# Fetching a stage's weights during the normalisation in front of it

**Profiler page.** One profiled execution on the slowest core, in us unless ns is written; L12 is line 12 of the kernel. 1 busy time (PEld: TensorE's weight loads), 2 busy tenths in 40 slices (PEclk: granted clock), 3 DMA queues, 4 the chain that ended last, 5 costly groups with the idle time before them and its releaser, 6 DMA issues. The chain is left out here.

```text
span 2997.7 us, 33170 instructions
## 1 busy us (share of the span) xinstructions
PE 2346.0 (78%) x11041; PEld 1599.6 (53%) x11043; DVE 2185.8 (73%) x3384; ACT 1407.7 (47%) x2646; POOL 1096.2 (37%) x593
## 2 busy tenths in 40 slices
PE   0677777667777549997889695899996589889599
PEld 0355355345355426664457374577774467633365
DVE  5698897699799565556664856688885668769566
ACT  2675764477566212222533433477763257520232
POOL 2199397079489301110144262000002300036176
PEclk9799799789799769998899897799998789989699
DMA  4131122113122026563000000122110021000021
GB/s 130 65 111 73 58 107 78 63 59 113 58 85 99 28 61 142 134 144 71 18 11 18 0 0 17 68 72 77 64 50 6 22 75 61 16 19 13 26 78 67
DMA packets 50915, 183.97 MB, mean 61 GB/s; under 512 B 11636, under 2 KB 24776, under 8 KB 33736
## 3 DMA queue, kind: packets, MB, share of 16 engines
q1 hardware_dynamic: 50248, 180.98, 19.4%
q0 software_dynamic: 512, 1.05, 0.1%
HBM read 177.55 MB, written 4.46 MB: 61 GB/s over the span
## 5 line engine op out<-in xcount | busy, mean ns | idle before, releaser
L478 ACT ACTIVATE m1x_R<-m1x_ph,m1s_W 128x512 f32<-128x512 f32 x256 | 176.4, 689 | 107.0 <-PE m1x_ph L293 106.2
L517 DVE TENSOR_TENSOR m1x_HS<-m1x_R,m1x_HS 128x512 fp32r<-128x512 f32 x256 | 175.8, 692 | 67.8 <-ACT m1x_HS L485 63.5
L1322 POOL TENSOR_TENSOR t2x_KM<-t2x_KT,t2x_HM 128x2048 f32<-128x2048 f32 x8 | 28.8, 3605 | 432.5 <-ACT t2x_KT L1395 414.3
L1673 POOL TENSOR_TENSOR t3xs_QH<-t3xs_HS,t3xa_Q 128x512 f32<-128x512 f32 x64 | 81.1, 1267 | 286.8 <-DVE t3xs_HS L1657 286.8
L814 DVE TENSOR_TENSOR m0x_T<-m0x_S,m0x_pb 128x512 f32<-128x512 f32 x128 | 88.1, 688 | 130.8 <-PE m0x_pb L293 130.7
L800 ACT ACTIVATE m0x_S<-m0x_pa 128x512 f32<-128x512 f32 x128 | 76.5, 598 | 214.0 <-PE m0x_pa L293 214.0
L2215 POOL TENSOR_TENSOR t0x0fs_HC<-t0x0fs_HS,t0x0f_CB 128x2048 f32<-128x2048 f32 (+1 forms) x33 | 144.6, 4403 | 22.3 <-DVE t0x0fs_HS L2195 22.1
L2215 POOL TENSOR_TENSOR t0x0bs_HC<-t0x0bs_HS,t0x0b_CB 128x2048 f32<-128x2048 f32 (+1 forms) x33 | 144.8, 4407 | 21.5 <-DVE t0x0bs_HS L2195 21.5
L2215 POOL TENSOR_TENSOR t0x1bs_HC<-t0x1bs_HS,t0x1b_CB 128x2048 f32<-128x2048 f32 (+1 forms) x33 | 144.8, 4407 | 21.3 <-DVE t0x1bs_HS L2195 21.3
L2215 POOL TENSOR_TENSOR t0x1fs_HC<-t0x1fs_HS,t0x1f_CB 128x2048 f32<-128x2048 f32 (+1 forms) x33 | 144.6, 4402 | 21.1 <-DVE t0x1fs_HS L2195 21.1
L779 PE MATMUL m0x_acc<-m0x_HF,m0s_W 128*128 128x512 f32 x256 | 131.3, 594 | 3.9 <-DVE m0x_HF L823 3.9
(11 more groups left out here) (937 smaller groups left out, 7353.3 us busy)
## 6 DMA issues: line engine op xcount, KB each, us to landing
m0x_GS<-m_gate_rows SPq DMA_DIRECT2D x64, 512.0 KB, 6.5
t0x0f_CB<-t0x0f_c_rows SPq DMA_DIRECT2D x16, 1024.0 KB, 4.7
t0x0b_CB<-t0x0b_c_rows SPq DMA_DIRECT2D x16, 1024.0 KB, 4.7
t0x1f_CB<-t0x1f_c_rows SPq DMA_DIRECT2D x16, 1024.0 KB, 4.6
t0x1b_CB<-t0x1b_c_rows SPq DMA_DIRECT2D x16, 1024.0 KB, 4.7
m1x_GS<-m_gate_rows SPq DMA_DIRECT2D x16, 1024.0 KB, 4.7
m1s_W<-in_L_w SPq DMA_DIRECT2D x16, 514.0 KB, 3.5
m2x_GS<-m_gate_rows SPq DMA_DIRECT2D x8, 1024.0 KB, 4.7
```

Of the source, the lines that this page charges most:

```text
L478: a.activation(R[:, s % 4, :], ph[s % 4][:, :], ACT.Relu, bias=W[:, e % RAW, weights.cut + c:weights.cut + c + 1]).then_inc(relu_ready, 1)
L517: v.tensor_tensor(HS[:, s % 4, 1, :], R[:, s % 4, :], HS[:, s % 4, 0, :].bitcast(F32), ALU.subtract).then_inc(low_made, 1)
L1322: nc.gpsimd.tensor_tensor(KM[:, i % 2, :, :], keys, spread(HM[:, :], W), ALU.mult).then_inc(km_made, 1)
L1673: nc.gpsimd.tensor_tensor(QH[:, s % 4, :], HS[:, s % 4, :], Q[:, c], ALU.mult).then_inc(read, 1)
```

**Timings so far.**

| what | value |
|---|---|
| measured, median of 3 (lowest to highest) | 3004.36 us (2999.48 to 3004.77) |
| the profiled execution | 2999.51 us, span 2997.7 us |
| busy, share of the span | PE 78%, DVE 73%, ACT 47%, POOL 37%, DMA queue 1 19.4% |
| first fetch issued after the normalisation: m0, m1, m2, m3 routers | 1038.75, 1868.50, 2388.29, 2810.66 us |
| the same: t1 projection, t2 attention, t3 recurrence | 1402.20, 2285.61, 2619.91 us |
| output bias issued, then its first matmul: m1 | 1895.16, 1896.72 us |
| output bias issued, then its first matmul: m2 | 2410.02, 2411.41 us |
| output bias issued: m3 | 2833.84 us |
| issue of one fetch on SyncE, most of them | 0.33 to 0.43 us |

**Task.**

```python
h = tok(x)
h = h + bidirectional_mamba(_layernorm(h))         # t0
h = h + grouped_experts(_layernorm(h))             # m0: router over 64 experts
h = h + chunked_mamba2(_layernorm(h))              # t1: h @ pre_w + pre_b first
h = h + relu_experts(_layernorm(h), 16, top 4)     # m1
h = h + attention(_layernorm(h))                   # t2
h = h + relu_experts(_layernorm(h), 8, top 1)      # m2
h = h + gated_recurrence(_layernorm(h))            # t3
h = h + quick_gelu_experts(_layernorm(h), 8, top 2)  # m3

# the start of an expert stage, and its end
logits = x_flat @ router_w + router_b
top_vals, top_idx = top_k(logits, K)
...
out = out + gate_e * (act(x_flat @ w1[e] + b1[e]) @ w2[e] + b2[e])
```

**Change tried.**

`normalise` takes a function that issues fetches on SyncE while the other engines normalise. The tiles and semaphores of these fetches move out of the blocks that used to issue them into the stage around both. In the expert stages these are the router's weight and bias, the output biases (not in m0) and the first experts' weights; in t1 the projection's weight, bias and scales and two masks, while the weights of the next part (`load_front`) are still issued after it; in t2 all eight tiles; in t3 all seven. What is waited for, and by whom, is the same.

```diff
-def normalise(nc, name, H, XT, ident, XN=None, eps=1e-5, known=None):
+def normalise(nc, name, H, XT, ident, XN=None, eps=1e-5, known=None, preload=None):
...
         with nc.Block() as block:
+            @block.sync
+            def _(sp):
+                if preload is not None:
+                    preload(sp)
+
...
+class Router:
+    def __init__(self, st, w, b, E):
+        self.w, self.b = w, b
+        self.wr = st.sb("wr", [P, E])
+        self.br = st.sb("br", [P, E])
+        self.loaded = st.sem("router_loaded")
+
+    def load(self, sp):
+        sp.dma_start(self.wr[:, :], self.w[:, :]).then_inc(self.loaded, 16)
+        sp.dma_start(self.br[:, :], self.b.partition_broadcast(P)).then_inc(self.loaded, 16)
...
 # route_softmax and route_grouped
-                sp.dma_start(wr[:, :], w_router[:, :]).then_inc(loaded, 16)
-                sp.dma_start(br[:, :], b_router.partition_broadcast(P)).then_inc(loaded, 16)
-                weights.start_loads(sp)
...
 # relu_experts and quick_experts
-                sp.dma_start(B2[:, :], b2[:, :]).then_inc(bias_loaded, 16)
                 sp.wait_ge(stored, 16 * GROUPS)
...
 # attend
-                for tile, src in ((WK, wk), (WQ, wq), (WV, wv), (WO, wo), (HM, head_mask), (LM, lane_mask)):
-                    sp.dma_start(tile[:, :], src).then_inc(loaded, 16)
-                sp.dma_start(GB[:, 0, :], gamma.partition_broadcast(P)).then_inc(loaded, 16)
-                sp.dma_start(GB[:, 1, :], beta.partition_broadcast(P)).then_inc(loaded, 16)
                 sp.wait_ge(loaded, 128)
...
 # mamba2_layer
+            def preload(sp):
+                sp.dma_start(WP[:, :], w["pre_w"]).then_inc(loaded, 16)
+                sp.dma_start(PB[:, :], w["pre_b"].partition_broadcast(P)).then_inc(loaded, 16)
+                sp.dma_start(GB[:, 0, :], w["pre_ln_g"]).then_inc(loaded, 16)
+                sp.dma_start(GB[:, 1, :], w["pre_ln_b"]).then_inc(loaded, 16)
+                sp.dma_start(cc["blocks"][:, :], consts["c_blocks"]).then_inc(loaded, 16)
+                sp.dma_start(cc["own"][:, :], consts["c_own"]).then_inc(loaded, 16)
+
+            normalise(nc, name + "n", H, XT, ident, XN, preload=preload)
...
 # relu_layer; m0 (without the bias) and m3 alike
+                def preload(sp):
+                    router.load(sp)
+                    bias.load(sp)
+                    weights.start_loads(sp)
+
+                normalise(nc, name + "n", H, XT, ident, preload=preload)
```

More of the change, by code:

```diff
@@ L178, in _, with __init__, load, route_softmax @@
                                             turned[:, g, :].rearrange("p (t c) -> p t c", c=P), ALU.add)
-def route_softmax(nc, name, XT, XR, ident, iota, w_router, b_router, E, K, gateF, gate_rows, stored, weights, bias):
+class Router:
[7 more added lines that the diff above has]
+        sp.dma_start(self.br[:, :], self.b.partition_broadcast(P)).then_inc(self.loaded, 16)
+class OutBias:
+    def __init__(self, st, source, E):
+        self.source = source
+        self.tile = st.sb("B2", [E, P])
+        self.loaded = st.sem("bias_loaded")
+    def load(self, sp):
+        sp.dma_start(self.tile[:, :], self.source[:, :]).then_inc(self.loaded, 16)
+def route_softmax(nc, name, XT, XR, ident, iota, router, E, K, gateF, gate_rows, stored, weights, bias):
     with Stage(nc, name) as st:
-        wr = st.sb("wr", [P, E])
-        br = st.sb("br", [P, E])
+        wr, br, loaded = router.wr, router.br, router.loaded
         logits = st.sb("logits", [P, TILES, E])
@@ L199, in route_softmax @@
         turned = st.ps("turned", [P, GROUPS, GROUP])
-        loaded = st.sem("loaded")
         x_rounded = st.sem("x_rounded")
@@ L387, in relu_experts @@
     with Stage(nc, name) as st:
-        B2 = st.sb("B2", [E, P])
+        B2, bias_loaded = b2.tile, b2.loaded
         R = st.sb("R", [P, 4, GROUP])
@@ L394, in relu_experts @@
         py = [st.ps(f"py{i}", [P, GROUP]) for i in range(2)]
-        bias_loaded = st.sem("bias_loaded")
         w_loaded, w_high, w_split = weights.loaded, weights.high_made, weights.split_made
@@ L561, in quick_experts @@
     with Stage(nc, name) as st:
-        B2 = st.sb("B2", [8, P])
+        B2, bias_loaded = b2.tile, b2.loaded
         GS = st.sb("GS", [P, 2, T])
@@ L834, in _, with route_grouped @@
                     v.tensor_tensor(H[:, t, :], H[:, t, :], out[:, :].rearrange("p (t c) -> p t c", c=P), ALU.add)
-def route_grouped(nc, name, XT, XR, ident, iota, earlier, w_router, b_router, GT_rows, gate_rows, stored, weights):
+def route_grouped(nc, name, XT, XR, ident, iota, earlier, router, GT_rows, gate_rows, stored, weights):
     E, NG, K, CAP = 64, 8, 8, 256
@@ L1236, in _, with __init__, load, attend @@
                     pool.wait_ge(gathered[g], 16 * GT)
-def attend(nc, name, H, XT, XN, ident, wq, wk, wv, wo, gamma, beta, head_mask, lane_mask):
+class AttentionWeights:
+    def __init__(self, st, wq, wk, wv, wo, gamma, beta, head_mask, lane_mask):
+        tiles = [st.sb(n, [P, P]) for n in ("WQ", "WK", "WV", "WO")]
+        self.WQ, self.WK, self.WV, self.WO = tiles
+        self.GB = st.sb("GB", [P, 2, P])
+        self.HM = st.sb("HM", [P, 8])
+        self.LM = st.sb("LM", [P, P // 2])
+        self.sources = ((self.WK, wk), (self.WQ, wq), (self.WV, wv), (self.WO, wo), (self.HM, head_mask), (self.LM, lane_mask))
+        self.scales = (gamma, beta)
+        self.loaded = st.sem("attention_loaded")
+    def load(self, sp):
+        for tile, src in self.sources:
+            sp.dma_start(tile[:, :], src).then_inc(self.loaded, 16)
+        for n in range(2):
+            sp.dma_start(self.GB[:, n, :], self.scales[n].partition_broadcast(P)).then_inc(self.loaded, 16)
+def attend(nc, name, H, XT, XN, ident, weights):
     NH, HD = 8, 16
@@ L1249, in attend @@
     with Stage(nc, name) as st:
[L1250 to L1256, removed]
+        WQ, WK, WV, WO, GB, HM, LM = (weights.WQ, weights.WK, weights.WV, weights.WO, weights.GB, weights.HM, weights.LM)
+        loaded = weights.loaded
         KT = st.sb("KT", [P, T])
@@ L1464, in attend, with __init__, load, gated_recurrence @@
         layer_norm(nc, name + "l", Y, TILES, P, GB, 1e-5, H)
-def gated_recurrence(nc, name, H, XT, ident, w):
+class RecurrenceWeights:
+    def __init__(self, st, w):
+        self.WO, self.WG, self.WK, self.WQ = (st.sb(n, [P, P]) for n in ("WO", "WG", "WK", "WQ"))
+        self.W1 = st.sb("W1", [P, 16])
+        self.W2 = st.sb("W2", [16, P])
+        self.B = st.sb("B", [P, 2])
+        self.w = w
+        self.mid_loaded = st.sem("mid_loaded")
+        self.loaded = st.sem("recurrence_loaded")
+    def load(self, sp):
+        w = self.w
+        for tile, src in ((self.W1, w["Wgk1"]), (self.W2, w["Wgk2"])):
+            sp.dma_start(tile[:, :], src).then_inc(self.mid_loaded, 16)
+        sp.dma_start(self.B[:, 0:1], w["bgk2"]).then_inc(self.mid_loaded, 16)
+        for tile, src in ((self.WK, w["Wk"]), (self.WQ, w["Wq"]), (self.WO, w["Wo"]), (self.WG, w["Wg"])):
+            sp.dma_start(tile[:, :], src).then_inc(self.loaded, 16)
+def gated_recurrence(nc, name, H, XT, ident, w, weights):
     NH, HK, HV, VI = 4, 16, 32, 16
@@ L1477, in gated_recurrence @@
         OV = st.sb("OV", [P, T])
-        WO = st.sb("WO", [P, P])
-        WG = st.sb("WG", [P, P])
+        WO, WG, WK, WQ, W1, W2, B = (weights.WO, weights.WG, weights.WK, weights.WQ, weights.W1, weights.W2, weights.B)
+        loaded, mid_loaded = weights.loaded, weights.mid_loaded
         with Stage(nc, name + "a") as sa:
@@ L1483, in gated_recurrence @@
             DEC = sa.sb("DEC", [P, T])
-            loaded = sa.sem("loaded")
             with Stage(nc, name + "g") as sg:
[L1486 to L1490, removed]
                 MID = sg.sb("MID", [16, T])
@@ L1496, in gated_recurrence @@
                 pB = sg.ps("pB", [P, T])
-                mid_loaded = sg.sem("mid_loaded")
                 mid_made = sg.sem("mid_made")
@@ L1512, in gated_recurrence @@
                 with nc.Block() as block:
[L1513 to L1519, removed]
                     @block.tensor
@@ L2798, in mamba2_layer @@
             XN = sp_.sb("XN", [P, TILES, P])
-            normalise(nc, name + "n", H, XT, ident, XN)
             WP = sp_.sb("WP", [P, 256])
@@ L2802, in mamba2_layer @@
             GB = sp_.sb("GB", [P, 2, 2])
+            loaded = sp_.sem("loaded")
+            def preload(sp):
[6 more added lines that the diff above has]
+            normalise(nc, name + "n", H, XT, ident, XN, preload=preload)
             PRE = sp_.sb("PRE", [P, TILES, 256])
@@ L2807, in mamba2_layer @@
             pp = sp_.ps("pp", [P, TILES, 256])
-            loaded = sp_.sem("loaded")
             made = sp_.sem("made")
@@ L2821, in _ @@
                 def _(sp):
[L2822 to L2827, removed]
                     load_front(sp, front, w, 0)
@@ L3016, in relu_layer @@
         def relu_layer(name, E, K, wr, br, w12, b2):
```

(44 more changed lines are left out.)

**Outcome.** New time over old: 0.988, so faster.

With the change the kernel takes 2967.28 us (median of 4 runs, 2966.76 to 2967.63), against 3004.19 us before: ratio 0.988, 95% interval 0.9863 to 0.9898, so 30.6 to 41.2 us faster. The forecast was 2972 us, 2963 to 2981.

The account below looks back on a forecast made before the run. The prediction took seven places to be bound by a serial start, TensorE idle until SyncE's last fetch landed. Removing waits of 13.8 + 14.6 + 4.4 = 32.8 us, less about 1 us, takes 3004.4 to 2972 us, range 2963 to 2981.

Parts of the forecast that it names:

- The sum of the waits: At seven block starts, time from first fetch issue to first matmul, plus output-bias waits: 13.8 + 14.6 + 4.4 = 32.8 us.
- the token mixers: Fetch waits removed at the starts of t1, t2 and t3: chunked projection 5.1, attention 6.6, recurrence 3.0, together 14.6 us.
- the 1 us that it set off for barriers: Deduction of about 1 us for barriers from the 32.8 us sum of gains.
- output biases: First matmul held by the output-bias fetch in three expert stages: 1.45, 1.56 and 1.39 us, 4.4 us in all.
- a shorter pause may let the clock help: A shorter TensorE pause may let the clock rise earlier; given no term of its own, allowed for in the low end.
- The wait goes and no new one replaces it: At all seven places, fetches fit into the normalisation of about ten microseconds, so their wait vanishes without a new one.
- the forecast of 13.8: Fetch waits ahead of the four routers vanish: 3.8 + 3.2 + 3.4 + 3.4 = 13.8 us.
- the early fetch of the first experts' weights: In the expert stages, claimed to save nothing, because GpSimd's splits end well before the experts begin.
- way to slower: Expert loops, about 1,000 us, lose 4% of TensorE clock: 3012 us; chance of slower by over 0.2%: 0.02.

**Why the prediction was right in its sum, and what it did not see.**

The main cause of the gain is that TensorE no longer waits for fetches that were issued only when the normalisation had ended. At all seven places, the starts of the routers of the four expert stages (m0 to m3) and of the three token mixers t1, t2 and t3, its idle time in front of the first product fell to 0.93 us, from 3.9 to 7.5. With the same tiles in the same places, but every fetch issued late again, the kernel was as slow as before (2996.8 against 2996.1 us beside it); with all of them early it was 33.7 us faster than the same runs, and 36.9 us in the first measurement.

**The sum of the waits held.** At the seven places TensorE's idle time fell by 28.1 us together, where the forecast took 13.8 + 14.6 = 28.4 us off for the routers and the token mixers. Of the 1 us that it set off for barriers (the meetings of all engines) no more than these 0.3 us shows, and no run shows the term itself. Forecast were 18.2 us in the four expert stages (13.8 for the routers, 4.4 for output biases) and 14.6 in the token mixers, 32.8 in all, less 1 us for barriers. Between the two traces, the way from a normalisation's first transpose to the first product of the experts shrank by 4.9, 5.0, 3.6 and 4.2 us, 17.7 in all. The stages of the three mixers kept 3.0 + 6.2 + 3.9 = 13.1 us, and with their fetches alone early the kernel was 13.4 us faster. That makes 30.8; the other 1.6 of the 32.4 us came in the experts' loops. The time, 2967.3 us, is 4.7 us below the 2972 forecast (the sum as written gives 2972.6) and inside its range; the execution profiled before was itself 4.7 us below the median before (2999.5 against 3004.2), and against it the gain is 31.9 us, as summed. What the slower executions before did differently no trace shows.

**That a shorter pause may let the clock help was said only in passing, as a reason for the low end.** It is a term of its own, which the sum put at nothing: the 32 matmuls of a router got 2.3, 1.9 and 1.7 us shorter in m0, m1 and m3, 5.9 us in all, and no shorter in m2. After the transposes of the normalisation the granted clock is full for about 3 us in these three stages; before, the wait for the fetch used that up, and the products ran at half the clock, 7.0 to 7.1 us; after, they take 4.8 to 5.3. In m2 the clock stood at 0.50 through the transposes and the pause in all nine traces, and there the products take 7.0 us still; why m2 differs is open. That it is the clock and not the arriving expert weights, two runs show: with only the routers' own fetches early, so that the experts' weights arrived during the products, these were as quick (4.5 to 4.8 us between first and last start, 4.4 to 4.9 with the change), and with all fetches early and a pause of 3 us put in front of the products they were slow again (6.3 to 6.6).

**"The wait goes and no new one replaces it" was the step that failed.** The waits for the fetches went, but VectorE, which makes the gates (how much of each expert a token gets) out of the router's logits, now works while GpSimd still splits the first experts' weights into a rounded part and a rest, and is held up: a subtraction of 0.23 us took 2.38, a conversion of 0.23 us took 1.37, each ending within 0.1 us after GpSimd's. The way from logits to gates got 1.4 + 2.4 + 1.2 + 1.1 = 6.1 us longer in the four stages. With the splits put behind the gates, 1.0, 2.3, 1.2 and 1.5 us of that were gone (37.9, 11.0, 5.9 and 6.9 us, against 38.9, 13.3, 7.1 and 8.4), so the cause is shown. Its price in the total isn't: from the gates to the first expert product m0, m1 and m3 then took 1.6, 3.3 and 3.8 us longer, as the splits came late. The Trainium skill, "SBUF — State Buffer", section "Who interferes with whom", says that VectorE and GpSimd share a pair of ports, that whoever comes first holds it for the whole instruction and the other blocks, and that a VectorE operation with two SBUF inputs, or a cast in a two-port mode, can be the one; the 2.38 us of the first and the 1.37 us of the second, with their ends at GpSimd's, agree; in which mode the conversion ran no trace shows.

These two errors, +5.9 and -6.1 us, cancel, which is why the routers' gates came 13.5 us nearer and the forecast of 13.8 looks exact. That they are equally large is luck. That they pull against each other is not: the earlier the logits come, the more of GpSimd's splits VectorE meets, and with that pause put in, its chain in m1 took 11.0 us again and not 13.3. With the routers' two fetches alone early, the kernel was 10.7 us faster and not 16 to 20: there too the way from logits to gates got longer, by 6 us.

**Smaller terms.** The output biases: from the gates to the experts' first bias product 6.5, 6.4 and 6.4 us became 5.0 in m1, m2 and m3, 4.3 us for a forecast of 4.4. But what the fetch gave there did not all reach the experts: the eight bias products took 7.0 us in m3 after the change, at a clock of 0.50, and 5.9 at 0.61 before, and 5.1 us for 5.9 in m1, at 0.70 for 0.60.

In t1 the front of the stage, up to the next block, gave 5.8 us for 5.1, but the stage kept 3.0, as the block behind took 89.2 us and 87.0 before (from its first fetch to that of the block after it). This is no cost of the change. The same kernel, executed again, took 85.7 us for that block, and its t1 stage 457.5 us and not 463.4; over the nine traces the block took 89.2 us twice, with its first 20 us at a clock of 0.57, 87.0 us once, at 0.66, and 85.4 to 85.7 us six times, at 0.74, with t1's fetches early in four of the six and late in two. The first 20 us of the block in two executions of the changed kernel (first the one in the tables above, then the later one), in the columns of the stretches above:

```profile
1422.97:1442.97 20.00, 19.94 (x75) 15.92 (x76) 2.74 (x6) 3.57 (x7) 3.67 (x4) 0.57 0.21 66
...
1418.07:1438.07 20.00, 19.95 (x83) 14.41 (x84) 5.60 (x12) 5.96 (x10) 3.67 (x4) 0.74 0.21 66
```

What sets that clock from one execution to the next no run shows.

That the early fetch of the first experts' weights is worth nothing by itself was read from the trace (the splits end before the experts begin) and not run alone. The forecast's way to slower, 4% of clock lost in the expert loops, didn't come: the mean granted clock was 0.892 before and 0.895 after.

**What to carry to other kernels.**

When a stage starts with fetches that depend on nothing, issue them in the stage in front; the gain is read from the trace as first issue to first product, place by place, and in TensorE's idle time it held here to 0.1 us at each of the seven places. Then follow the chain that moves up, past the removed wait: ask what clock it will start at and which other engine, one that did not move, it will now work beside. Two such effects of 6 us each were hidden here in a sum that came out right. And read a stage's gain from more than one execution: t1 alone differed by 5.9 us between two executions of the same kernel.

**What the runs showed of the hardware that was not expected.**

The granted clock was full for about 3 us after the transposes ended although TensorE was idle then (3.0 us in m1 before the change), and with the change it fell after the same 3.0 us although TensorE had been at work for the last 2.1 of them. So the work that came next ran at full clock as far as it fell into that time: 32 products in 7.0 us or in 4.8 to 5.3. Which places get it is stable: m0, m1 and m3 in each of the nine traces, m2 in none.

VectorE instructions of 64 and 128 columns lasted until a GpSimd subtraction of 1024 columns had ended, up to 2.38 us for 0.23, with no semaphore between them, while index searches of 0.17 us beside such a split kept their length. The profile counts this as VectorE's busy time (2191.0 us after, 2185.8 before) and not as a wait, so it is found by the durations of single instructions alone.
